# Graph layer plus attention layer on one core: the alpha @ hw product as three fp32r matmuls on high and low parts

### Which function is being tuned?

```
h = relu(layernorm(x))
hw, q, k = h @ weight, h @ wq, h @ wk
alpha = maximum(q @ k.T, 0) * (adj != 0)
alpha = softmax(alpha, axis=1)            # over the rows n of alpha[b, n, m]
x = x + alpha @ hw                        # the product that the change touches
h = relu(layernorm(x))
x = x + attention(h, adj, 16 heads of 32) # q, k, v, masked softmax, output projection
```

### What was edited?

`alphaT` and the scaled `hw` are each kept as a high part in fp32r and a low part, the rest. ScalarE copies `alphaT` to its high part, and `scale_hw` now writes the high part of `hw`; VectorE subtracts to get both low parts (`alpha_lo`, `lo_hw`). `alpha_hw` becomes three fp32r matmuls and waits for the low parts. In TensorE's step the first quarter of the first value projection (its first three matmuls) goes ahead of the second graph's `alpha_hw`. ScalarE copies unit 2's transposes before the second `scale_hw`; VectorE masks unit 7 behind both residual sums and the norm's statistics instead of between the sums.

```diff
 exp_alpha:
+                wait(act, alpha_exp, n, 1, 1)
+                nc.scalar.activation(alphaT_hi[:], alphaT[:], ACT.Copy).then_inc(alpha_hi_ready, 1)
 scale_hw:
-                nc.scalar.activation(hw[:, b], banks[:, hw_bank[b]], ACT.Copy,
+                nc.scalar.activation(hw_hi[:, b], banks[:, hw_bank[b]], ACT.Copy,
                                      scale=alpha_rsum[:, b:b + 1]).then_inc(hw_ready, 1)
 ScalarE step:
+                if prev:
+                    copy_probsT(g, 2)
                 if more:
                     scale_hw(n, 1)
-                copy_probsT(g, 2)
+                if not prev:
+                    copy_probsT(g, 2)
 VectorE, new:
+            def alpha_lo(n):
+                wait(dve, alpha_hi_ready, n, 1, 1)
+                nc.vector.tensor_tensor(alphaT_lo[:], alphaT[:], alphaT_hi[:].bitcast(F32),
+                                        ALU.subtract).then_inc(alpha_split, 1)
+
+            def lo_hw(n, b):
+                wait(dve, alpha_ready, n, 1, 1)
+                wait(dve, hw_ready, n, 2, b + 1)
+                nc.vector.scalar_tensor_tensor(hw_lo[:, b], banks[:, hw_bank[b]], alpha_rsum[:, b:b + 1],
+                                               hw_hi[:, b].bitcast(F32), ALU.mult,
+                                               ALU.subtract).then_inc(hw_split, 1)
 VectorE, before the loop:
+            split_lo_half(WK, 0)
             mask_alpha(0)
+            split_lo_half(WK, 1)
             alpha_sums(0)
-            split_lo_weight(WK)
+            alpha_lo(0)
+            lo_hw(0, 0)
             dve.wait_ge(hw_done, 2)
-            split_h0(1)
+            hi_h0(1)
+            lo_hw(0, 1)
+            lo_h0(1)
 VectorE step:
                 if prev and more:
                     alpha_sums(n)
+                    alpha_lo(n)
 ...
                 normalise(g, 4)
                 row_max(g, 6)
+                if prev and more:
+                    lo_hw(n, 0)
+                    lo_hw(n, 1)
                 if more:
                     residual0(n, 1 - parity, 0)
-                mask_scores(g, parity, 7)
-                if more:
                     residual0(n, 1 - parity, 1)
                     graph_stats(1, n, xs[:, 1 - parity], 0)
                     graph_stats(1, n, xs[:, 1 - parity], 1)
                     mean_var_eps(1, n)
+                mask_scores(g, parity, 7)
                 row_max(g, 7)
 alpha_hw:
-                wait(pe, hw_ready, n, 2, b + 1)
-                nc.tensor.matmul(banks[:, hw_bank[b]], alphaT[:, b], hw[:, b], start=True,
+                wait(pe, alpha_split, n, 1, 1)
+                wait(pe, hw_split, n, 2, b + 1)
+                nc.tensor.matmul(banks[:, hw_bank[b]], alphaT_hi[:, b], hw_hi[:, b], start=True, stop=False)
+                nc.tensor.matmul(banks[:, hw_bank[b]], alphaT_hi[:, b], hw_lo[:, b], start=False, stop=False)
+                nc.tensor.matmul(banks[:, hw_bank[b]], alphaT_lo[:, b], hw_hi[:, b], start=False,
                                  stop=True).then_inc(ao_done, 1)
 TensorE step:
                 if more:
                     alpha_hw(n, 0)
                 transpose_probs(g, 3, more)
-                if more:
-                    alpha_hw(n, 1)
                 if not prev:
                     pe.wait_ge(split_done, WV + 1)
-                project_v(g, 0, more)
+
+                project_v(g, 0, more, 0, 1)
+                if more:
+                    alpha_hw(n, 1)
+                project_v(g, 0, more, 1, C)
                 project_v(g, 1, more)
```

More of the change, by code:

```diff
@@ L87, in graph_layers_kernel @@
         alphaT = sb("alphaT", [P, PAIR, P])
+        alphaT_hi = sb("alphaT_hi", [P, PAIR, P], F32R)
+        alphaT_lo = sb("alphaT_lo", [P, PAIR, P], F32R)
         alpha_nmax = sb("alpha_nmax", [P, PAIR])
@@ L90, in graph_layers_kernel @@
         alpha_rsum = sb("alpha_rsum", [P, PAIR])
-        hw = sb("hw", [P, PAIR, D])
+        hw_hi = sb("hw_hi", [P, PAIR, D], F32R)
+        hw_lo = sb("hw_lo", [P, PAIR, D], F32R)
         v = sb("v", [P, PAIR, D])
@@ L169, in graph_layers_kernel @@
         hw_ready = sem("hw_ready")
+        hw_split = sem("hw_split")
+        alpha_hi_ready = sem("alpha_hi_ready")
+        alpha_split = sem("alpha_split")
         ao_done = sem("ao_done")
@@ L211, in graph_layers_kernel @@
         staged = [[stage[2]], [xn1[:], v[:]], [stage[0]], [stage[1]], [stage[0]]]
+        zeros = tT[:].rearrange("p c b n -> p (c b n)")[:, 0:D]
         def over_pairs(eng, step):
@@ L584, in masks, with hi_h0 @@
                 nc.vector.tensor_scalar(edgeT[:], adjT_sb[:], 0.0, None, ALU.not_equal).then_inc(mask_ready, 1)
-            def split_h0(n):
+            def hi_h0(n):
                 wait(dve, hT0_ready, n, 1, 1)
                 nc.vector.tensor_copy(hT0_hi[:], hT0[:]).then_inc(hT0_hi_ready, 1)
-                lo_h0(n)
             def scale_h0(n):
@@ L671, in residual1, with split_lo_half @@
                                         ALU.add).then_inc(y_ready, 1)
+            def split_lo_half(i, half):
+                hi, lo = split_into[i]
+                dve.wait_ge(split_hi, i + 1)
+                part = slice(half * C // 2, (half + 1) * C // 2)
+                last = nc.vector.tensor_tensor(lo[:, part], staged[i][0][:, part], hi[:, part].bitcast(F32),
+                                               ALU.subtract)
+                if half == 1:
+                    last.then_inc(split_done, 1)
             def split_lo_weight(i):
@@ L684, in m_row @@
                                         ALU.subtract).then_inc(m_ready, 1)
-            nc.vector.memset(hw[:, 0], 0.0).then_inc(zeros_ready, 1)
+            nc.vector.memset(zeros, 0.0).then_inc(zeros_ready, 1)
             norm0_stats(0, 0)
@@ L689, in _ @@
             masks(0, 0)
-            split_h0(0)
+            hi_h0(0)
+            lo_h0(0)
             for r in range(C):
@@ L898, in project_k, with project_v @@
                 by_columns(banks[:, qk_bank[c], PAIR * P:], k_hi, k_lo, chunk(c), hT1_hi, hT1_lo).then_inc(qk_done, 1)
-            def project_v(g, b, more):
-                if b == 0:
+            def project_v(g, b, more, first=0, end=C):
+                if b == 0 and first > 0:
+                    pass
+                elif b == 0:
                     wait(pe, probsT_ready, g, UNITS, 3)
@@ L909, in project_v @@
                     wait(pe, y_ready, g, 2, -1)
-                by_rows(banks[:, v_bank[b]], hT1_hi, hT1_lo, b, v_hi, v_lo).then_inc(v_done, 1)
+                last = by_rows(banks[:, v_bank[b]], hT1_hi, hT1_lo, b, v_hi, v_lo, first, end)
+                if end == C:
+                    last.then_inc(v_done, 1)
             def scores(g, half, more):
@@ L1000, in _ @@
             for i in range(2):
-                nc.tensor.matmul(banks[:, t_bank[0]], hw[:, 0, 0:P], hw[:, 0], start=True, stop=True)
+                nc.tensor.matmul(banks[:, t_bank[0]], zeros[:, 0:P], zeros, start=True, stop=True)
             for c in range(C):
@@ L1072, in step @@
                 transpose_probs(g, 3, more)
+                if not prev:
+                    pe.wait_ge(split_done, WV + 1)
+                project_v(g, 0, more, 0, 1)
                 if more:
                     alpha_hw(n, 1)
-                if not prev:
-                    pe.wait_ge(split_done, WV + 1)
-                project_v(g, 0, more)
+                project_v(g, 0, more, 1, C)
                 project_v(g, 1, more)
```

### What did one profiled run look like?

One profiled execution on the slowest core, in us unless ns is written; L12 is line 12 of the kernel. 1 busy time (PEld: TensorE's weight loads), 2 busy tenths in 40 slices (PEclk: granted clock), 3 DMA queues, 4 the chain that ended last, 5 costly groups with the idle time before them and its releaser, 6 DMA issues.

```text
span 1512.2 us, 35167 instructions
## 1 busy us (share of the span) xinstructions
PE 1502.1 (99%) x12980; PEld 1320.7 (87%) x12980; DVE 996.7 (66%) x2127; ACT 904.7 (60%) x3117; POOL 194.2 (13%) x133
## 2 busy tenths in 40 slices
PE   9999999999999999999999999999999999999998
PEld 5898888998888988889988889888899888898887
DVE  5775676665676656766656766657666567665565
ACT  4565565565665655655655656556556556565566
POOL 0011111011101011110111010111101111101100
PEclk9999999999999999999999999999999999999999
DMA  6111121111111111111112110111111211112000
GB/s 219 60 49 51 49 56 42 42 35 49 56 42 49 34 49 49 56 42 42 35 49 56 42 49 28 55 49 56 42 42 35 49 56 42 51 34 47 22 15 29
DMA packets 65349, 73.50 MB, mean 49 GB/s; under 512 B 21168, under 2 KB 37552, under 8 KB 65328
## 3 DMA queue, kind: packets, MB, share of 16 engines
q1 hardware_dynamic: 63600, 72.95, 16.8%
q10 hardware_dynamic: 1728, 0.27, 0.1%
HBM read 56.37 MB, written 16.84 MB: 48 GB/s over the span
## 4 chain that ended last, share of the span: by engine, by line
PE 96%; DVE 2%; ACT 1%; DMA 1%; issue 0%; POOL 0%; SPq 0%; DVEq 0%
PE banks L809 12%; PE banks L810 12%; PE banks L811 12%; PE banks L798 12%; PE banks L797 11%; PE banks L799 11%; PE banks L952 7%; PE banks L924 5%; PE banks L963 4%; PE banks L858 4%; PE banks L873 3%; PE banks L821 2%; PE banks L1009 1%; DVE probs L653 0%; DMA probs<-in_L_gnn_Wo 0%; DVE probs L641 0%
## 5 line engine op out<-in xcount | busy, mean ns | idle before, releaser
L444 ACT ACTIVATE probs<-probs,nmax 128x128 f32<-128x128 f32 x1024 | 398.2, 398 | 61.2 <-DVE nmax L646 60.6
L641 DVE SCALAR_TENSOR_TENSOR probs<-banks,mask_add 128x512 f32<-128x512 f32 x256 | 169.9, 684 | 169.9 <-PE banks L963 163.9
L444 ACT ACTIVATION_READ_ACCUMULATOR probs<-probs,nmax 128x1 f32 x1024 | 201.2, 196 | 0.0
L653 DVE TENSOR_TENSOR probs<-probs,rsums 128x512 f32<-128x512 f32 x256 | 180.0, 703 | 8.7
L646 DVE TENSOR_REDUCE nmax<-probs 128x4 f32<-128x512 f32 x256 | 171.2, 679 | 0.1
L451 ACT ACTIVATE probs<-banks 128x512 f32<-128x512 f32 x256 | 144.2, 592 | 20.5 <-PE banks L952 18.6
L809 PE MATMUL banks<-hT_hi,wq_hi 128*128 128x256 f32 x512 | 149.7, 292 | 0.1
L809 PE MATMUL banks<-hT_hi,m_hi 128*128 128x256 f32 x512 | 146.9, 287 | 0.8 <-DVE hT_lo L602 0.6
L952 PE MATMUL banks<-ident,probs 128*128 128x128 f32 x1024 | 145.4, 274 | 0.9 <-DVE probs L653 0.9
L811 PE MATMUL banks<-hT_hi,wk_lo 128*128 128x256 f32 x512 | 143.5, 280 | 0.0
L810 PE MATMUL banks<-hT_lo,wq_hi 128*128 128x256 f32 x512 | 143.5, 280 | 0.0
(11 more groups left out here) (102 smaller groups left out, 3651.0 us busy)
## 6 DMA issues: line engine op xcount, KB each, us to landing
x_in_sb<-in_x SPq DMA_DIRECT2D x32, 512.0 KB, 3.5
out_x<-xs SPq DMA_DIRECT2D x31, 512.0 KB, 3.8
xT_sb<-in_xT SPq DMA_DIRECT2D x30, 512.0 KB, 3.3
norm_row<-norm_rows SPq DMA_DIRECT2D x30, 256.0 KB, 4.8
adj_sb<-in_adj SPq DMA_DIRECT2D x32, 128.0 KB, 2.2
adjT_sb<-in_adjT SPq DMA_DIRECT2D x32, 128.0 KB, 2.3
probs<-in_L_gnn_wq SPq DMA_DIRECT2D x4, 256.0 KB, 6.3
probs<-in_L_gnn_wk SPq DMA_DIRECT2D x4, 256.0 KB, 6.8
```

Source lines behind the costliest of these rows:

```text
L444: last = nc.scalar.activation(probs[:, u, j], probs[:, u, j], ACT.Exp, bias=nmax[:, u, j:j + 1], accum_out=sums[:, u, j:j + 1])
L641: nc.vector.scalar_tensor_tensor(probs[:, u], banks[:, 0:HC, i * P:(i + 1) * P], SCALE, mask_b, ALU.mult, ALU.add).then_inc(score_masked, 1)
L653: nc.vector.tensor_tensor(probs[:, u], probs[:, u], rsums[:, u].rearrange("p (h a) -> p h a", a=1).to_broadcast([P, HC, P]), ALU.mult).the ...
```

### How long did it take before?

| | |
|---|---|
| time, median of 3 runs | 1514.58 us (1514.52 to 1514.77) |
| profiled execution | 1514.26 us, span 1512.2 us |
| TensorE (PE) busy | 1502.1 us, 99% |
| VectorE (DVE) / ScalarE (ACT) busy | 996.7 us, 66% / 904.7 us, 60% |
| chain of work that ended last | PE 96%, DVE 2%, ACT 1%, DMA 1% |
| granted TensorE clock | 1.00 in the middle of the run |
| matmuls of `alpha_hw` (L873) | 128 instructions, 65.7 us, mean 595 ns |
| PE's waits for `hw` before L873, whole run | 1.1 us, in 2 waits |

### Faster or slower?

New time over old: 1.0029, so close to no change.

The change made the kernel slower: 1518.57 us (median of 20 runs, 1516.11 to 1522.66) against 1514.72 us, a ratio of 1.0029 with a 95% interval of 1.0022 to 1.0036: a small loss, but clear of the noise. Not only the median moved: the 20 runs of before lie within 1.3 us, those of after within 6.5 us. The profiled execution took 1519.24 us.

A forecast was written before the change was run, and what follows sets the result against it. TensorE, busy for 99% of the span and carrying 96% of the chain of waits, was taken to bound the kernel. The terms -10.5 + 2 + 1 = -7.5 us gave 1507 us, predicted as 1506.5 us, range 1503.5 to 1511.5.

The forecast's parts named there:

- 0.16 us less per graph: On TensorE, three fp32r matmuls (0.70 us) replace an fp32 product (0.86 us); about 10.5 us saved for 64 graphs.
- about 0.2 us to spare: Before the second product, VectorE's subtraction ends near 718.9 us and TensorE arrives near 719.1, so it need not wait.
- The term behind it, 0.06 us per step: In each step, normalising unit 6 and splitting the next input come just when TensorE asks: about 2 us in all.
- For the start 1 us was forecast: Before the loop nothing stands between the two products, so TensorE waits there: about 1 us more.
- The way to the other side: VectorE runs late; norm, unit 6 and input's split stall TensorE 0.5 us in 31 steps: near 1520 us; slower 0.06.

### Why was the prediction wrong?

The forecast was 1506.5 us, a gain of 8 us; the kernel lost 3.9 us.

**Main cause.** The cheaper products gain what was counted, but TensorE now waits for work on VectorE that it did not need before, and that eats the gain. With the low part of `hw` left out of the changed kernel, and nothing else, it takes 1507.85 us instead of 1518.57. Part of that is TensorE's clock, which was at its full level in three of those four runs and in only four of the twenty of the change: between runs at full clock the difference is about 8.7 us, and between the two traced executions, in both of which the clock fell at the end, 6.7 us, 4.9 of them in the middle steps. That the wait counts for more than the added work itself was seen with two more edits, GpSimd's bias addition moved behind VectorE's last normalising and unit 7's mask back in its old place: 1513.84 us with both, 1506.99 us when the subtractions stay (but for the two before the loop) and nothing waits for them, 1503.28 us without them. The last is 0.77% less than before (interval 0.61% to 0.94%); about 1 us of it is not the products' gain but a wait at the end that the kernel before has as well. What turns the lost gain into a loss is the end: there VectorE's normalising, now later, meets a GpSimd addition. Moving that addition alone brought 1518.57 to 1514.67 us.

**The arithmetic was right.** The prediction counted 0.16 us less per graph, 0.33 us per step of two graphs. With nothing in the way the step (from alpha's scores of one pair to those of the next) fell from 46.19 to 45.85 us, 0.34 us, 10.1 us over the 29 middle steps; the steps of the changed kernel gave back 9.7 us of that.

**The step that failed: "about 0.2 us to spare" before the second product.** The sum put the end of VectorE's subtraction at 1.7 us after the projection's last matmul had given way and TensorE's arrival at 1.9 us. TensorE's arrival was right (1.85 us). But the chain took 1.96 us: ScalarE's 0.26 and 0.69 us as forecast, then 0.12 us until VectorE starts, 0.75 us of subtraction instead of 0.69, and 0.14 us until TensorE starts. The hand-offs from ScalarE to VectorE and from VectorE to TensorE were left out, 0.26 us together. So TensorE waits 0.11 us, and the first matmul behind the wait takes 0.31 us to the next instead of 0.23. Over the middle steps, without the two in which VectorE stands still (told below), the second product loses 0.16 us per step, 4.5 us in all, where the prediction had nothing.

**The term behind it, 0.06 us per step, came out at 0.09.** Unit 7's mask, moved in front of the norm, makes unit 6 late too, and its transposes on TensorE lose 0.09 us per step, 2.6 us in all. Both losses are the changed kernel's distances between matmul starts less those of the kernel that took 1503.28 us. Together they make the step 46.10 us instead of 45.85. With the mask put back alone it is 46.02 us and the second product still loses 0.16 us; with the low part left out alone it is 46.01 us, unit 6's transposes still lose 0.08 us, and 0.07 us more are lost in the projections behind them. So taking away one wait alone shows only 0.08 us.

**VectorE's pauses were not foreseen.** In the changed kernel and the three others in which TensorE waits for the low part, VectorE stood still for 2.0 to 3.0 us before a residual sum, in the same two middle steps; in the changed kernel that cost TensorE 2.5 us. With subtractions of the same size that nothing waits for they were there too (2.8 us); in the kernels without the subtractions, before among them, none was longer than 1.2 us, and none cost TensorE anything. That pauses of this length come with the added work is shown. What VectorE waits for can be read too: that sum waits for GpSimd's bias addition, and GpSimd had been idle since 659.09 us, and for TensorE's output projection. The trace's record of the projection's signal has it at 670.01 us, though the projection's last matmul started at 666.40 and ended, as modelled, at 666.80; in most steps the signal stands 0.01 us behind that end. In the kernel before it is late as well in seven of the steps, by 0.8 to 1.5 us, but only once is VectorE there early enough to stand still for more than 1 us. Why the signal is late, and why by 2.6 to 3.8 us in two steps once the subtractions are there, stays open.

**For the start 1 us was forecast, and 2.9 us were lost** up to alpha's product of pair 2. Two waits of 0.29 and 0.62 us for the low parts stand before the loop, and one of 1.53 us in the first step; without the low part the same stretch is 1.5 us shorter. About 1 us lies in the first 17 us, in the weights' products that the change does not touch (11.5 us for 24 instructions, 10.6 before). There the trace shows the clock: matmul starts are 0.85 us or more apart until 5.08 us in the kernel before and until 7.05 us in the changed one, and 0.43 us or little more behind that; the record of the full clock begins at 4.5 and 7.2 us. In the traces of the other runs it begins between 4.3 and 7.3 us, so whether the change has a part in this is not shown.

**The end was not seen at all, though the trace of before shows it.** There too, in the last step with a next pair, one normalising takes 2.90 us beside the bias addition, but TensorE waits only 0.50 us for it, and the clock stays at 1.00. The change starts that normalising later relative to TensorE, it takes 2.86 us, the wait becomes 1.59 us, and the clock then falls to 0.50, the 1.2 GHz level. The wait adds 1.0 us and the slow stretch 1.6 us in the profiled execution. With the addition moved away, the normalising takes 0.69 us, the clock stays at 1.00 and the median falls by 3.9 us. The Trainium skill's page "SBUF — State Buffer" (Who interferes with whom) says that a VectorE instruction with two inputs in SBUF contends with a GpSimd instruction that reads SBUF, and that the shared pair of ports is an exclusive lock. The trace agrees: 2.86 us, ending about 0.55 us after GpSimd's 2.35 us, against 0.69 alone. With the mask put back alone the same meeting came up in the first step with another GpSimd instruction (2.88 us beside 2.35 us) in the profiled execution; that kernel's median gained only 1.2 us (1517.40 us).

**The way to the other side came near by its number, not by its mechanism.** The prediction's rival, waits of 0.5 us in each step for the norm, unit 6 and the input's split, put the time near 1520 us. The waits were 0.25 us per step, most of it before the second product, and the rest came from VectorE's pauses, the start and the end. That its time is close to 1518.57 us is luck.

**What stays open.** Some runs with the addition moved still had a mean clock of 0.999 and took up to 3.2 us more than their median; those executions have no trace, and what lowers their clock was not found.

### What carries over to other kernels?

When a product on a saturated engine is made cheaper by preparing its operands elsewhere, add up the new chain with every hand-off in it, read from the traces (here 0.26, 0.12 and 0.14 us from engine to engine), not with durations alone; a margin of 0.2 us over three engines was none. On a kernel in which several engines arrive just in time, taking away one wait can show little as long as the others stay (0.08 us of 0.25 here): count them together. Before delaying work on VectorE, look in the trace for instructions of its kind that are several times longer than their fellows, and at what GpSimd does beside them: a delay can carry others into that meeting, and TensorE's idle time there may cost its clock as well.

### What did the runs show of the hardware?

- A VectorE tensor-tensor operation on two SBUF operands that took 0.69 us alone took 2.86 to 2.90 us beside a GpSimd operation of 2.35 to 2.39 us: each time it ended about 0.55 us after GpSimd did, which fits an operation that is held back more than one that is slowed. VectorE's operations with one operand in PSUM (0.75 us at 721.33, 0.68 us at 721.99 in the changed kernel) showed no such growth beside GpSimd's centring, which ran from 721.44 to 723.85 us.
- An idle time of TensorE of 1.59 us was followed by a granted clock of 0.50 (1.2 GHz), and so was one of 2.24 us in the kernel with the mask put back (0.50 from 87 to 89 us), while one of 0.50 us in the kernel before left it at 1.00. But one of 1.53 us in the first step of the changed kernel left it at 1.00 too, so the length of one idle time alone does not tell. The Trainium skill's page "TensorE: Matmul & The Clock Gate" (What's actually happening) says that the clock is set by how busy TensorE has been recently; the falls behind 1.59 and 2.24 us agree.
- The first fp32r matmul of 512 columns behind a wait (722.22 us in the changed kernel) holds TensorE for 0.31 us instead of 0.23, the first one behind fp32 transposes (721.32 us) for 0.32 us: a short wait costs about 0.08 us more than itself.
- In the changed kernel the signal of TensorE's output projection stood 3.2 and 2.8 us behind the modelled end of its last matmul in two steps, where 0.01 us is usual; VectorE stood still for 2.6 and 2.2 us.
